# Emitting 32 of the 172 FP4 quantisation units in the projection phase instead of the attention phase

## The chip, the cores and the metric

One Trainium2 chip, 8 cores. Every core runs the same program on one of the 8 batch elements (2048 tokens of 1024 features); nothing passes between the cores. The metric is device time in microseconds (us) of the slowest core, lower is better.

A core has five engines with a queue of instructions each, worked off in order: PE (TensorE, matmul), VectorE (DVE in the rows), ScalarE (ACT), GpSimd (POOL) and SyncE (SP). In this kernel SP issues all loads and POOL all stores; neither computes.

## The reference, cut to what matters

A layernorm feeds two branches whose results are added to the input: hyperbolic attention, and a gated FFN whose activations and weights are all rounded to FP4 in blocks of 16.

```python
def fp4_quant_dequant(x):                 # blocks of 16 along the last dim
    scale = max(max|block| / 6, 1e-12)
    xn = block / scale
    q = GRID[searchsorted(MID, |xn|)] * sign(xn) * scale
def fp4_linear(x, w):
    return einsum('bsk,nk->bsn', fp4_quant_dequant(x), fp4_quant_dequant(w))

xn = layernorm(x)                                   # x: 8 x 2048 x 1024
Q, K = poincare_fully_connected(xn, z_q, b_q), poincare_fully_connected(xn, z_k, b_k)
V = xn @ w_v.T + b_v                                # 16 heads of 64
att = softmax(Q K^T / 8) V
h = silu(fp4_linear(xn, w_gate)) * fp4_linear(xn, w_up)     # 2816 wide
out = x + att + fp4_linear(h, w_down)
```

All arithmetic is float32. Each core quantises all three weight matrices (gate, up: 1024 x 2816; down: 2816 x 1024) and its own xn (1024 x 2048) for itself.

## The kernel before, in words

The program is written by hand through a small recorder (`P.op`): each operation is appended to one engine's list, and the recorder works out which semaphore counts it must wait for from the tiles it reads and writes. An engine runs its list in the order in which the source emits it. A wait on a DMA is a wait for the count that its semaphore will have when all DMAs emitted so far under the same name are done; all spills and the quantised stores share the name `sp`. `P.barrier()` lets all engines wait for everything.

There are a start (norms of the projection weights) and four phases, with a barrier between each.

**Phase 1, projections** (the loop over `tc`, 4 chunks of 512 tokens, counted 0 to 3). `p1_reps_xn` (L477) broadcasts the row statistics with four small matmuls and makes the chunk's normalised input `xn_t` (L495, L498). `proj_poincare` (L325) makes q: for each of 8 row blocks 8 matmuls (L336) into one of two PSUM banks, then a chain of steps that go back and forth between VectorE and ScalarE (L350 to L374), for two blocks at a time, ending in a column sum on PE (L380). The weights come over SP (L330), two tiles deep. The scaling of q at its end (`tail`: L408 to L410 on ScalarE, L412 and the reciprocal L414 on VectorE, a broadcast matmul L415 on PE, eight products L419 on VectorE, eight spills L423 on POOL) is deferred: it is emitted inside the k projection, behind its first two blocks of matmuls. Then `proj_poincare` makes k, `p1_xload` (L431) loads the next chunk's x, and `p1_v_wave` makes V in two waves of 8 steps (L515, weights over SP at L507); k's tail is emitted behind the second step of wave 0. Each wave ends in four evictions from PSUM by VectorE (L523, L529). Between the waves stands `p1_stats` (L438), the sums for the next chunk's layernorm, and behind wave 1 `p1_rows` (L450), a chain of short steps on single rows on VectorE and ScalarE that gives the statistics for the next `p1_reps_xn`. At the end of a chunk POOL spills `xn_t` (L555).

**Phase 2, attention** (4 chunks of 512 queries x 8 pairs of heads = 32 iterations). `load_pair` loads q and k of the next pair over SP (L685, L690). PE makes the scores (L707), ScalarE their exponentials (L717), PE the products with V (L724) into two PSUM banks. VectorE copies the banks out (L732, L736), and POOL moves a row of sums (L739). After 8 iterations the chunk is divided by its sums (L743 to L749) and spilled (L752).

Into this phase the quantisation is threaded: `emit_qtile` (L591) is one unit, a tile of 128 x 512 or 128 x 256 that is loaded over SP (L593, buffer `nx_in`), worked by 20 VectorE instructions (L596 to L652) and stored by POOL (L654) from buffer `nx_u`. The unit's write to `nx_u` (L611) waits until the store before has landed. There are 172 units in the list `qunits`: 32 of xn, then 48 of the gate, 48 of the up and 44 of the down weights. `per_iter` of them (rounded up: 6) are emitted at the head of each iteration, ahead of its matmuls and copies, until the list is empty.

**Phase 3** is the gated FFN from the quantised tensors in DRAM (L785, L791, quantising h on VectorE), **phase 4** the down projection and the sum (L897, L911, L915).

Of the kernel before, what the change touches and what calls it, by code (L numbers as in the profile page):

```python
# [141 lines left out]
def build(S=2048):  # L142
    assert S % 512 == 0
    NCH1 = S // 512
# [437 lines left out]
    nxin = b_scr[:, 0:512]  # L582
    nxt = b_scr[:, 512:1024]
    nxu = b_scr[:, 1024:1536]
    nxa = b_scr[:, 1536:2048]
    nxg = b_scr[:, 2048:2560]
    nxh = b_scr[:, 2560:3072]
    nxbm = b_ct[:, 0:32]
    nxsc = b_ct[:, 32:64]

    def emit_qtile(src, dst, r0, cs, W):  # L591
        nb = W // 16
        P.op(SY, lambda e: e.dma_start(  # L593
            out=nxin[:, 0:W], in_=src[r0:r0 + 128, cs:cs + W]),
            writes=["nx_in"], dma="xn0")
        P.op(VE, lambda e: e.transpose(nxt[:, 0:W], nxin[:, 0:W]),  # L596
             reads=["nx_in"], writes=["nx_t"])
        P.op(VE, lambda e: e.reduce_max(
            nxbm[:, 0:nb], nxt[:, 0:W].rearrange("p (b c) -> p b c", c=16),
            AX.X, apply_absolute_value=True),  # L600
            reads=["nx_t"], writes=["nx_bm"])
        P.op(VE, lambda e: e.tensor_scalar(nxsc[:, 0:nb], nxbm[:, 0:nb],
                                           1.0 / 6.0, 1e-12, A.mult, A.max),
             reads=["nx_bm"], writes=["nx_sc"])
        P.op(VE, lambda e: e.reciprocal(nxbm[:, 0:nb], nxsc[:, 0:nb]),
             reads=["nx_sc"], writes=["nx_bm"])
        scb = nxsc[:, 0:nb].rearrange("p (b o) -> p b o", o=1) \
            .broadcast_to([128, nb, 16])
        rcb = nxbm[:, 0:nb].rearrange("p (b o) -> p b o", o=1) \
            .broadcast_to([128, nb, 16])  # L610
        P.op(VE, lambda e: e.tensor_tensor(  # L611
            nxu[:, 0:W].rearrange("p (b c) -> p b c", c=16),
            nxt[:, 0:W].rearrange("p (b c) -> p b c", c=16), rcb, A.mult),
            reads=["nx_t", "nx_bm"], writes=["nx_u"])
        P.op(VE, lambda e: e.scalar_tensor_tensor(  # L615
            nxa[:, 0:W], nxu[:, 0:W], -1.0, nxu[:, 0:W], A.mult, A.max),
            reads=["nx_u"], writes=["nx_a"])
        P.op(VE, lambda e: e.tensor_scalar(nxg[:, 0:W], nxa[:, 0:W],  # L618
                                           0.25, None, A.is_gt),
             reads=["nx_a"], writes=["nx_g"])  # L620
        for th in (0.75, 1.25, 1.75):
            P.op(VE, lambda e, th=th: e.scalar_tensor_tensor(  # L622
                nxg[:, 0:W], nxa[:, 0:W], th, nxg[:, 0:W], A.is_gt, A.add),
                reads=["nx_a", "nx_g"], writes=["nx_g"])
        P.op(VE, lambda e: e.tensor_scalar(nxh[:, 0:W], nxa[:, 0:W],
                                           2.5, None, A.is_gt),
             reads=["nx_a"], writes=["nx_h"])
        P.op(VE, lambda e: e.scalar_tensor_tensor(  # L628
            nxh[:, 0:W], nxa[:, 0:W], 3.5, nxh[:, 0:W], A.is_gt, A.add),
            reads=["nx_a", "nx_h"], writes=["nx_h"])  # L630
        P.op(VE, lambda e: e.scalar_tensor_tensor(
            nxg[:, 0:W], nxg[:, 0:W], 0.5, nxh[:, 0:W], A.mult, A.add),
            reads=["nx_g", "nx_h"], writes=["nx_g"])
        P.op(VE, lambda e: e.tensor_scalar(nxh[:, 0:W], nxa[:, 0:W],
                                           5.0, None, A.is_gt),
             reads=["nx_a"], writes=["nx_h"])
        P.op(VE, lambda e: e.scalar_tensor_tensor(
            nxg[:, 0:W], nxh[:, 0:W], 2.0, nxg[:, 0:W], A.mult, A.add),
            reads=["nx_h", "nx_g"], writes=["nx_g"])
        P.op(VE, lambda e: e.tensor_tensor(  # L640
            nxt[:, 0:W].rearrange("p (b c) -> p b c", c=16),
            nxg[:, 0:W].rearrange("p (b c) -> p b c", c=16), scb, A.mult),
            reads=["nx_g", "nx_sc"], writes=["nx_t"])
        P.op(VE, lambda e: e.tensor_scalar(nxa[:, 0:W], nxu[:, 0:W],
                                           0.0, None, A.is_ge),
             reads=["nx_u"], writes=["nx_a"])
        P.op(VE, lambda e: e.tensor_mul(nxa[:, 0:W], nxa[:, 0:W], nxt[:, 0:W]),  # L647
             reads=["nx_a", "nx_t"], writes=["nx_a"])
        P.op(VE, lambda e: e.scalar_tensor_tensor(
            nxg[:, 0:W], nxa[:, 0:W], 2.0, nxt[:, 0:W], A.mult, A.subtract),  # L650
            reads=["nx_a", "nx_t"], writes=["nx_g"])
        P.op(VE, lambda e: e.transpose(nxu[:, 0:W], nxg[:, 0:W]),  # L652
             reads=["nx_g"], writes=["nx_u"])
        P.op(GP, lambda e: e.dma_start(  # L654
            out=dst[r0:r0 + 128, cs:cs + W], in_=nxu[:, 0:W]),
            reads=["nx_u"], dma="sp")

    qunits = []
    for tc in range(NCH1):
        for kt in range(KT):  # L660
            qunits.append((xn_sp, xq_sp, kt * 128, tc * 512, 512))
    for wsrc, wdst, R, C in [(wg_T, wqg_d, D, II), (wu_T, wqu_d, D, II),
                             (wd_T, wqd_d, II, D)]:
        for rt in range(R // 128):
            c0 = 0
            while c0 < C:
                W = min(512, C - c0)
                qunits.append((wsrc, wdst, rt * 128, c0, W))
                c0 += W
# [316 lines left out]
```

How the kernel before makes its waits and increments, by code:

```python
            def body(eng):  # L112
                for waits, fn, sem, inc in self.ops[name]:
                    for s in sorted(waits):
                        v = waits[s]
                        if hwm.get(s, -1) >= v:
                            continue
                        eng.wait_ge(sems[s], v)
                        hwm[s] = v
                    if fn is None:
                        if inc:
                            eng.nop(nofuse=True).then_inc(sems[sem], inc)
                        continue
                    fn(eng).then_inc(sems[sem], inc)
```

## Time and profile before

| | before |
|---|---|
| median of 3 runs | 6690.12 us (6675.49 to 7075.34) |
| the profiled execution: time | 6690.36 us |
| its span on the slowest core, first to last instruction | 6688.5 us |
| spans of the 8 cores | 6654.3 to 6688.5 us |
| busy, share of the span: PE / VectorE / ScalarE / POOL | 68% / 50% / 14% / 3% |
| start, to 190 us | 190 us |
| phase 1, 190 to 1462 us, a chunk | 1272 us, 311 to 329 us |
| phase 2, 1462 to 4534 us | 3072 us |
| phase 3, 4534 to 5891 us | 1357 us |
| phase 4, 5891 us to the end | 798 us |

A busy share is an average over the four phases, which have different limits, so a stage is read by itself: what each engine does in it, and what its idle time waits for. The granted clock of PE (PEclk) is a share of full speed, 2.4 GHz; 0.5 is its lower level of 1.2 GHz, and values between are means over a stretch. A row of the busy times by stage has the stretch, its length, the busy us (and number of instructions) of PE, of PE's weight loads, of DVE, ACT and POOL, then PEclk, the mean share of the DMA engines and the GB/s. In the order of time a row begins with its start and its length in us; a bracket behind a row is the engine's idle time before it and what released it. A float32 matmul of the source shows as two matmul instructions.

### The profile page before, as it was taken

The numbers are of one execution on the slowest core, as the hardware profiler recorded it, in microseconds if no ns is written. First come the engines' busy times: TensorE is split into PE (matmuls) and PEld (weight loads), VectorE is DVE, ScalarE is ACT, GpSimd is POOL, SyncE is SP. The second block draws the span as 40 slices with busy tenths as digits, with TensorE's granted clock in tenths as the row PEclk, the third lists the DMA queues.
The fourth block names the chain that finished last, engine by engine and source line by source line (L and its number), as shares of the span: only waits on it lengthen the run. The fifth ranks groups of instructions, "written<-read, shape, count | busy, mean of one in ns | idle before, by whom it ended". The sixth has DMA issues, their size and how long they took to land.

```text
span 6688.5 us, 46014 instructions; the slowest of 8 cores (6654.3 to 6688.5 us)
## 1 busy us (share of the span) xinstructions
PE 4523.5 (68%) x10500; PEld 1710.1 (26%) x10500; DVE 3341.8 (50%) x5022; ACT 956.4 (14%) x1732; POOL 224.2 (3%) x422
## 2 busy tenths in 40 slices
PE   4687878784554554544554354577999999877777
PEld 1122222221211111211211121223444444333333
DVE  0223232327777677766677767712776666610000
ACT  2222221221111111101111011120000000000000
POOL 0000000000000000000000000000000000000000
PEclk9888889887776776776776677788999999988888
DMA  1131313131111111111111111102111111023433
GB/s 51 44 103 52 113 54 107 51 104 49 40 49 45 47 46 47 45 40 52 42 42 46 47 46 48 48 18 85 35 34 36 38 38 38 26 99 121 124 118 110
DMA packets 186603, 397.55 MB, mean 59 GB/s; under 512 B 20833, under 2 KB 68065, under 8 KB 182514
## 3 DMA queue, kind: packets, MB, share of 16 engines
q1 hardware_dynamic: 155090, 286.46, 14.7%
q0 software_dynamic: 31264, 108.16, 4.3%
q8 instruction: 109, 1.79, 0.1%
q14 instruction: 140, 1.15, 0.1%
HBM read 286.41 MB, written 108.00 MB: 59 GB/s over the span
## 4 chain that ended last, share of the span: by engine, by line
PE 44%; DVE 30%; DMA 15%; issue 8%; ACT 2%; DVEq 1%; SPq 0%; POOLq 0%; ACTq 0%; PEldq 0%
PE psB L791 9%; PE psA L785 9%; PE psB L336 9%; DVE b_scr L622 5%; PE psA L897 4%; PE psB L897 4%; PE psA L515 3%; DMA wqu_d<-b_scr 3%; DMA wqg_d<-b_scr 2%; DMA wqd_d<-b_scr 2%; DMA out_fm<-b_scr 2%; DVE b_scr L615 2%; DVE b_scr L611 2%; DVE b_scr L628 2%; DVE b_scr L647 2%
## 5 line engine op out<-in xcount | busy, mean ns | idle before, releaser
L724 PE MATMUL psB<-b_x,b_vt 128*65 128x512 f32 x832 | 472.7, 652 | 1185.4 <-DVE b_xn L736 1185.4
L785 PE MATMUL psA<-b_vt,b_qk 128*128 128x512 f32 x1408 | 722.9, 595 | 70.2 <-DMA b_qk<-wqu_d 37.9
L791 PE MATMUL psB<-b_vt,b_qk 128*128 128x512 f32 x1408 | 722.4, 595 | 24.5 <-DVE b_xn L799 24.5
L336 PE MATMUL psB<-b_xn,b_pw 128*128 128x512 f32 x1024 | 583.1, 658 | 104.1 <-PE psB L336 33.6
L717 ACT ACTIVATE b_x<-psA 128x512 f32<-128x512 f32 x416 | 248.7, 598 | 2545.9 <-PE psA L707 2543.9
L707 PE MATMUL psA<-b_qk 64*128 64x512 f32 x2048 | 550.7, 634 | 16.9 <-DMA b_qk<-k_sp 11.6
L724 PEld LDWEIGHTS psB<-b_x,b_vt 128*65 128x65 f32 x832 | 121.6, 151 | 1460.6 <-issue 1460.6
L897 PE MATMUL psA<-b_vt,b_qk 128*128 128x512 f32 x704 | 332.6, 614 | 102.1 <-DMA b_qk<-wqd_d 55.9
L785 PEld LDWEIGHTS psA<-b_vt,b_qk 128*128 128x128 f32 x1408 | 266.5, 191 | 415.8 <-issue 415.8
L897 PE MATMUL psB<-b_vt,b_qk 128*128 128x512 f32 x704 | 330.2, 610 | 62.4 <-DVE b_scr L911 62.4
L622 DVE SCALAR_TENSOR_TENSOR b_scr<-b_scr 128x512 f32<-128x512 f32 x516 | 344.3, 667 | 54.7 <-DVE b_scr L618 0.9
L791 PEld LDWEIGHTS psB<-b_vt,b_qk 128*128 128x128 f32 x1408 | 266.6, 191 | 369.4 <-issue 369.4
L707 PEld LDWEIGHTS psA<-b_qk 64*128 64x128 f32 x2048 | 289.2, 188 | 280.1 <-issue 277.8
L911 DVE SCALAR_TENSOR_TENSOR b_scr<-psA,b_scr 128x512 f32<-128x512 f32 x16 | 11.1, 692 | 658.5 <-DMA b_scr<-at_sp 307.1
L611 DVE TENSOR_TENSOR b_scr<-b_scr,b_ct 128x512 f32<-128x512 f32 x172 | 114.8, 668 | 385.4 <-DMA wqu_d<-b_scr 102.8
L336 PEld LDWEIGHTS psB<-b_xn,b_pw 128*128 128x128 f32 x1024 | 162.0, 196 | 532.7 <-issue 532.7
L515 PE MATMUL psA<-b_pw,b_xn 128*128 128x512 f32 x512 | 241.7, 624 | 30.2 <-DMA b_pw<-wv_T 29.9
L724 PE MATMUL psB<-b_at,b_vt 128*65 128x512 f32 x512 | 261.5, 592 | 0.0
L799 DVE SCALAR_TENSOR_TENSOR b_xn<-psB,b_xn 128x2048 f32<-128x2048 f32 x22 | 50.4, 2292 | 412.9 <-ACT b_xn L797 412.9
L724 PE MATMUL psB<-b_qk,b_vt 128*65 128x512 f32 x384 | 232.4, 691 | 24.6 <-DVE b_xn L736 24.6
L745 PE MATMUL psA<-b_xn 16*128 16x512 f32 x64 | 65.3, 1122 | 253.5 <-DVE b_xn L743 227.1
L350 DVE SCALAR_TENSOR_TENSOR b_scr<-psB,b_sm,b_at 128x512 f32<-128x512 f32 x64 | 47.7, 750 | 330.5 <-PE psB L380 277.7
(159 smaller groups left out, 4914.7 us busy)
## 6 DMA issues: line engine op xcount, KB each, us to landing
b_qk<-wqd_d SPq DMA_DIRECT2D x88, 512.0 KB, 3.7
b_pw<-wv_T SPq DMA_DIRECT2D x64, 512.0 KB, 3.8
b_qk<-k_sp SPq DMA_DIRECT2D x128, 256.0 KB, 5.5
hq_sp<-b_qk POOLq DMA_DIRECT2D x22, 1024.0 KB, 4.2
b_vt<-hq_sp SPq DMA_DIRECT2D x88, 256.0 KB, 4.0
b_pw<-zq_t SPq DMA_DIRECT2D x40, 512.0 KB, 3.5
b_pw<-zk_t SPq DMA_DIRECT2D x40, 512.0 KB, 3.5
b_scr<-wd_T SPq DMA_DIRECT2D x44, 256.0 KB, 3.2
```

Source lines behind the costliest of these rows:

```text
L336: P.op(TE, lambda e, wb=wb, kt=kt, pv=pv: e.matmul(pv, wb[:, kt * 128:(kt + 1) * 128], xn_t[kt], start=(kt == 0), stop=(kt == KT - 1)), re ...
L515: e.matmul(pvv, xn_t[kt][:, tt * 128:(tt + 1) * 128], wb[:, nh2 * 512:(nh2 + 1) * 512], start=(kt == 0), stop=(kt == KT - 1)),
L611: P.op(VE, lambda e: e.tensor_tensor(nxu[:, 0:W].rearrange("p (b c) -> p b c", c=16), nxt[:, 0:W].rearrange("p (b c) -> p b c", c=16), rcb ...
L615: P.op(VE, lambda e: e.scalar_tensor_tensor(nxa[:, 0:W], nxu[:, 0:W], -1.0, nxu[:, 0:W], A.mult, A.max), reads=["nx_u"], writes=["nx_a"])
L622: P.op(VE, lambda e, th=th: e.scalar_tensor_tensor(nxg[:, 0:W], nxa[:, 0:W], th, nxg[:, 0:W], A.is_gt, A.add), reads=["nx_a", "nx_g"], wri ...
L628: P.op(VE, lambda e: e.scalar_tensor_tensor(nxh[:, 0:W], nxa[:, 0:W], 3.5, nxh[:, 0:W], A.is_gt, A.add), reads=["nx_a", "nx_h"], writes=[" ...
L707: P.op(TE, lambda e, hp=hp, tk=tk, par=par, bank=bank: e.matmul(psA[:, bank * 512:(bank + 1) * 512], K2buf[hp % 2][par * 64:(par + 1) * 64 ...
L717: P.op(SC, lambda e, tk=tk, par=par, bank=bank: e.activation(Et[par][tk], psA[:, bank * 512:(bank + 1) * 512], AF.Exp, scale=0.125), reads ...
L724: P.op(TE, lambda e, hp=hp, tk=tk, par=par: e.matmul(psB[0:65, par * 512:(par + 1) * 512], vt_t[tk][:, (2 * hp + par) * 65:(2 * hp + par) ...
L785: P.op(TE, lambda e, m=m, kt=kt, n=n: e.matmul(psA[:, n * 512:(n + 1) * 512], wgbuf[m % 2][:, kt * 128:(kt + 1) * 128], xq_t[kt][:, n * 51 ...
L791: P.op(TE, lambda e, m=m, kt=kt, n=n: e.matmul(psB[:, n * 512:(n + 1) * 512], wubuf[m % 2][:, kt * 128:(kt + 1) * 128], xq_t[kt][:, n * 51 ...
L897: P.op(TE, lambda e, kt=kt, m=m, pp=pp: e.matmul(pp[:, (m % 4) * 512:(m % 4) * 512 + 512], wdbuf[kt % 2][:, m * 128:(m + 1) * 128], hqbuf[kt],
```

## The change

`emit_qtile` moves ahead of phase 1, and its buffers, its tile names and the semaphore name of its load become parameters. The list of the 140 weight units (`_qw`) is made first. The first 8 x `NCH1` = 32 of them (all from the gate matrix: 27 of 128 x 512 and 5 of 128 x 256) are emitted in phase 1, two at each of four places in a chunk, from a set of buffers of their own (`p1q_slots`, in free parts of `b_at` and `b_ct`; one tile per step, so not double-buffered) and with their own load semaphore `pq0`. Their stores use `sp` as before. The other 108 weight units stay in phase 2, now ahead of the 32 units of xn, and `per_iter` is worked out from 140 units: 5.

Called A to D in what follows: A behind q (ahead of k with q's tail), B behind `p1_xload` (ahead of V wave 0 with k's tail), C behind `p1_stats` (ahead of V wave 1), D behind V wave 1 (ahead of `p1_rows`).

```diff
+    def emit_qtile(src, dst, r0, cs, W, SL=None, NM="nx_", ch="xn0"):
+        nb = W // 16
+        if SL is None:
+            _in, _t, _u, _a, _g, _h = nxin, nxt, nxu, nxa, nxg, nxh
+            _bm, _sc = nxbm, nxsc
+        else:
+            _in, _t, _u, _a, _g, _h, _bm, _sc = SL
...
+        P.op(SY, lambda e: e.dma_start(
+            out=_in[:, 0:W], in_=src[r0:r0 + 128, cs:cs + W]),
+            writes=[K_in], dma=ch)
+        P.op(VE, lambda e: e.transpose(_t[:, 0:W], _in[:, 0:W]),
+             reads=[K_in], writes=[K_t])
...
+        P.op(VE, lambda e: e.transpose(_u[:, 0:W], _g[:, 0:W]),
+             reads=[K_g], writes=[K_u])
+        P.op(GP, lambda e: e.dma_start(
+            out=dst[r0:r0 + 128, cs:cs + W], in_=_u[:, 0:W]),
+            reads=[K_u], dma="sp")
+    _qw = []
+    for _wsrc, _wdst, _R, _C in [(wg_T, wqg_d, D, II), (wu_T, wqu_d, D, II),
+                                 (wd_T, wqd_d, II, D)]:
...
+    N_P1Q = min(8 * NCH1, len(_qw))
+    _qw_p1 = _qw[:N_P1Q]
+    _qw_rest = _qw[N_P1Q:]
+    p1q_slots = (b_at[:, 5120:5632], b_at[:, 5632:6144], b_at[:, 6144:6656],
+                 b_at[:, 6656:7168], b_at[:, 7168:7680], b_at[:, 7680:8192],
+                 b_ct[:, 64:96], b_ct[:, 96:128])
+    p1q_next = [0]
+
+    def p1_qunit(n=1):
+        for _ in range(n):
+            if p1q_next[0] < len(_qw_p1):
+                emit_qtile(*_qw_p1[p1q_next[0]], SL=p1q_slots, NM="pq_",
+                           ch="pq0")
+                p1q_next[0] += 1
...
         tq_tail = proj_poincare("q", zq_t, 0, q_sp, tcs)
+        p1_qunit(2)
         tk_tail = proj_poincare("k", zk_t, 32, k_sp, tcs, tail_hook=tq_tail)
         if tc + 1 < NCH1:
             p1_xload(tc + 1)
+        p1_qunit(2)
         p1_v_wave(tc, 0, hook=tk_tail)
         if tc + 1 < NCH1:
             p1_stats()
+        p1_qunit(2)
         p1_v_wave(tc, 1)
+        p1_qunit(2)
         if tc + 1 < NCH1:
             p1_rows()
...
-    qunits = []
+    qunits = list(_qw_rest)
     for tc in range(NCH1):
         for kt in range(KT):
             qunits.append((xn_sp, xq_sp, kt * 128, tc * 512, 512))
-    for wsrc, wdst, R, C in [(wg_T, wqg_d, D, II), (wu_T, wqu_d, D, II),
-                             (wd_T, wqd_d, II, D)]:
...
     per_iter = (len(qunits) + NC2 * 8 - 1) // (NC2 * 8)
```

## Rows read from the trace of the kernel before

**Rows 1.** Busy time by stage: a chunk of phase 1, then phase 2.
```profile
836.00:1151.00 315.00, 248.39 (x459) 71.03 (x457) 89.34 (x125) 74.67 (x126) 12.87 (x24) 0.89 0.26 80
1462.00:4534.00 3072.00, 1583.62 (x4160) 599.03 (x4160) 2060.53 (x3604) 526.57 (x1024) 143.42 (x268) 0.73 0.15 45
```

**Rows 2.** Order of time, VectorE, phase 2: units' first steps (start, length, engine).
```profile
2033.18 0.67 DVE L596 STREAM_TRANSPOSE b_scr<-b_scr 128x512 f32<-128x512 f32 x1
...
2049.10 0.67 DVE L596 STREAM_TRANSPOSE b_scr<-b_scr 128x512 f32<-128x512 f32 x1
...
2069.43 0.69 DVE L596 STREAM_TRANSPOSE b_scr<-b_scr 128x512 f32<-128x512 f32 x1
...
2082.95 0.40 DVE L596 STREAM_TRANSPOSE b_scr<-b_scr 128x256 f32<-128x256 f32 x1
...
2094.73 0.67 DVE L596 STREAM_TRANSPOSE b_scr<-b_scr 128x512 f32<-128x512 f32 x1
```

**Rows 3.** Order of time, POOL: the sums' moves that end iterations 27 to 31.
```profile
4199.73 0.51 POOL L739 DMA_DIRECT2D b_xn<-b_xn  x1 [3.90 <-DVE b_xn L736]
...
4300.21 0.51 POOL L739 DMA_DIRECT2D b_xn<-b_xn  x1 [3.90 <-DVE b_xn L736]
...
4369.93 0.51 POOL L739 DMA_DIRECT2D b_xn<-b_xn  x1 [3.89 <-DVE b_xn L736]
...
4402.99 0.49 POOL L739 DMA_DIRECT2D b_xn<-b_xn  x1 [29.74 <-DVE b_xn L736]
...
4447.45 0.48 POOL L739 DMA_DIRECT2D b_xn<-b_xn  x1 [41.19 <-DVE b_xn L736]
```

**Rows 4.** Order of time, PE: the first product with V in an iteration.
```profile
2066.78 1.94 PE L724 MATMUL psB<-b_x,b_vt 128*65 128x512 f32 x2 [49.97 <-DVE b_xn L736]
```

**Rows 5.** Order of time, VectorE, chunk 2 of phase 1, between q and k.
```profile
960.70 0.69 DVE L374 TENSOR_TENSOR b_qk<-b_x 128x512 f32<-128x512 f32 x1
...
967.66 3.34 DVE L414 RECIPROCAL b_at<-b_at 1x512 f32<-1x512 f32 x1
987.12 4.87 DVE L419 TENSOR_TENSOR b_qk<-b_qk,psA 128x512 f32<-128x512 f32 x8 [16.12 <-PE psA L415]
```

**Rows 6.** Order of time, PE, the same place.
```profile
965.57 2.08 PE L336 MATMUL psB<-b_xn,b_pw 128*128 128x512 f32 x2
...
985.89 1.12 PE L415 MATMUL psA<-b_at,b_sm 1*128 1x512 f32 x2
```

**Rows 7.** Order of time, VectorE, the same chunk: the last step of k's chain.
```profile
1069.11 0.69 DVE L374 TENSOR_TENSOR b_qk<-b_x 128x512 f32<-128x512 f32 x1
```

**Rows 8.** Order of time, PE, V wave 0, up to the statistics.
```profile
1073.85 7.13 PE L515 MATMUL psA<-b_pw,b_xn 128*128 128x512 f32 x16
...
1081.96 3.70 PE L515 MATMUL psA<-b_pw,b_xn 128*128 128x512 f32 x8
...
1095.05 10.03 PE L515 MATMUL psA<-b_pw,b_xn 128*128 128x512 f32 x16 [5.17 <-DMA b_pw<-wv_T]
...
1112.75 1.02 PE L442 MATMUL psB<-b_x,b_sm 128*1 128x512 f32 x2
```

**Rows 9.** Order of time, VectorE: evictions of wave 1, chunks 1, 3.
```profile
840.23 0.69 DVE L529 SCALAR_TENSOR_TENSOR b_vt<-psA,b_sm 128x512 f32<-128x512 f32 x1 [42.47 <-PE psA L515]
...
842.80 0.69 DVE L529 SCALAR_TENSOR_TENSOR b_vt<-psA,b_sm 128x512 f32<-128x512 f32 x1 [0.17 <-DVE b_vt L529]
843.41 0.67 DVE L451 TENSOR_SCALAR b_at<-psB 1x512 f32<-1x512 f32 x1
...
1456.35 0.69 DVE L529 SCALAR_TENSOR_TENSOR b_vt<-psA,b_sm 128x512 f32<-128x512 f32 x1 [27.57 <-PE psA L515]
```

**Rows 10.** DMA issues by line: count, KB each, median us from issue to landing.
```profile
b_pw<-wv_T SPq DMA_DIRECT2D x64, 512.0 KB, 3.8
...
wqg_d<-b_scr POOLq DMA_DIRECT2D x40, 256.0 KB, 3.9
...
xn_sp<-b_xn POOLq DMA_DIRECT2D x32, 256.0 KB, 9.6
```

More of the change, by code:

```diff
@@ L294, in build @@
     P.barrier()
+    nxin = b_scr[:, 0:512]
+    nxt = b_scr[:, 512:1024]
+    nxu = b_scr[:, 1024:1536]
+    nxa = b_scr[:, 1536:2048]
+    nxg = b_scr[:, 2048:2560]
+    nxh = b_scr[:, 2560:3072]
+    nxbm = b_ct[:, 0:32]
+    nxsc = b_ct[:, 32:64]
+    def emit_qtile(src, dst, r0, cs, W, SL=None, NM="nx_", ch="xn0"):
[5 more added lines that the diff above has]
+            _in, _t, _u, _a, _g, _h, _bm, _sc = SL
+        K_in, K_t, K_u, K_a, K_g, K_h, K_bm, K_sc = (
+            NM + "in", NM + "t", NM + "u", NM + "a", NM + "g", NM + "h",
+            NM + "bm", NM + "sc")
+        P.op(SY, lambda e: e.dma_start(
[3 more added lines that the diff above has]
+             reads=[K_in], writes=[K_t])
+        P.op(VE, lambda e: e.reduce_max(
+            _bm[:, 0:nb], _t[:, 0:W].rearrange("p (b c) -> p b c", c=16),
+            AX.X, apply_absolute_value=True),
+            reads=[K_t], writes=[K_bm])
+        P.op(VE, lambda e: e.tensor_scalar(_sc[:, 0:nb], _bm[:, 0:nb],
+                                           1.0 / 6.0, 1e-12, A.mult, A.max),
+             reads=[K_bm], writes=[K_sc])
+        P.op(VE, lambda e: e.reciprocal(_bm[:, 0:nb], _sc[:, 0:nb]),
+             reads=[K_sc], writes=[K_bm])
+        scb = _sc[:, 0:nb].rearrange("p (b o) -> p b o", o=1) \
+            .broadcast_to([128, nb, 16])
+        rcb = _bm[:, 0:nb].rearrange("p (b o) -> p b o", o=1) \
+            .broadcast_to([128, nb, 16])
+        P.op(VE, lambda e: e.tensor_tensor(
+            _u[:, 0:W].rearrange("p (b c) -> p b c", c=16),
+            _t[:, 0:W].rearrange("p (b c) -> p b c", c=16), rcb, A.mult),
+            reads=[K_t, K_bm], writes=[K_u])
+        P.op(VE, lambda e: e.scalar_tensor_tensor(
+            _a[:, 0:W], _u[:, 0:W], -1.0, _u[:, 0:W], A.mult, A.max),
+            reads=[K_u], writes=[K_a])
+        P.op(VE, lambda e: e.tensor_scalar(_g[:, 0:W], _a[:, 0:W],
+                                           0.25, None, A.is_gt),
+             reads=[K_a], writes=[K_g])
+        for th in (0.75, 1.25, 1.75):
+            P.op(VE, lambda e, th=th: e.scalar_tensor_tensor(
+                _g[:, 0:W], _a[:, 0:W], th, _g[:, 0:W], A.is_gt, A.add),
+                reads=[K_a, K_g], writes=[K_g])
+        P.op(VE, lambda e: e.tensor_scalar(_h[:, 0:W], _a[:, 0:W],
+                                           2.5, None, A.is_gt),
+             reads=[K_a], writes=[K_h])
+        P.op(VE, lambda e: e.scalar_tensor_tensor(
+            _h[:, 0:W], _a[:, 0:W], 3.5, _h[:, 0:W], A.is_gt, A.add),
+            reads=[K_a, K_h], writes=[K_h])
+        P.op(VE, lambda e: e.scalar_tensor_tensor(
+            _g[:, 0:W], _g[:, 0:W], 0.5, _h[:, 0:W], A.mult, A.add),
+            reads=[K_g, K_h], writes=[K_g])
+        P.op(VE, lambda e: e.tensor_scalar(_h[:, 0:W], _a[:, 0:W],
+                                           5.0, None, A.is_gt),
+             reads=[K_a], writes=[K_h])
+        P.op(VE, lambda e: e.scalar_tensor_tensor(
+            _g[:, 0:W], _h[:, 0:W], 2.0, _g[:, 0:W], A.mult, A.add),
+            reads=[K_h, K_g], writes=[K_g])
+        P.op(VE, lambda e: e.tensor_tensor(
+            _t[:, 0:W].rearrange("p (b c) -> p b c", c=16),
+            _g[:, 0:W].rearrange("p (b c) -> p b c", c=16), scb, A.mult),
+            reads=[K_g, K_sc], writes=[K_t])
+        P.op(VE, lambda e: e.tensor_scalar(_a[:, 0:W], _u[:, 0:W],
+                                           0.0, None, A.is_ge),
+             reads=[K_u], writes=[K_a])
+        P.op(VE, lambda e: e.tensor_mul(_a[:, 0:W], _a[:, 0:W], _t[:, 0:W]),
+             reads=[K_a, K_t], writes=[K_a])
+        P.op(VE, lambda e: e.scalar_tensor_tensor(
+            _g[:, 0:W], _a[:, 0:W], 2.0, _t[:, 0:W], A.mult, A.subtract),
+            reads=[K_a, K_t], writes=[K_g])
+        P.op(VE, lambda e: e.transpose(_u[:, 0:W], _g[:, 0:W]),
[3 more added lines that the diff above has]
+            reads=[K_u], dma="sp")
@@ new lines, in build @@
+    _qw = []
+    for _wsrc, _wdst, _R, _C in [(wg_T, wqg_d, D, II), (wu_T, wqu_d, D, II),
+                                 (wd_T, wqd_d, II, D)]:
+        for _rt in range(_R // 128):
+            _c0 = 0
+            while _c0 < _C:
+                _W = min(512, _C - _c0)
+                _qw.append((_wsrc, _wdst, _rt * 128, _c0, _W))
+                _c0 += _W
+    N_P1Q = min(8 * NCH1, len(_qw))
[4 more added lines that the diff above has]
+                 b_ct[:, 64:96], b_ct[:, 96:128])
@@ L580, in build @@
          writes=["sel"], dma="cc")
[L582 to L656, printed above, removed]
@@ L661, in build @@
             qunits.append((xn_sp, xq_sp, kt * 128, tc * 512, 512))
-    for wsrc, wdst, R, C in [(wg_T, wqg_d, D, II), (wu_T, wqu_d, D, II),
-                             (wd_T, wqd_d, II, D)]:
[L664 to L669, printed above, removed]
     per_iter = (len(qunits) + NC2 * 8 - 1) // (NC2 * 8)
```

## The prediction

> **What bounds the kernel now.** I read the busy times by stage first, then the order of time of each engine inside phase 2 and phase 1. Phase 2 (attention) is the long stage: 3072 us, in which PE is busy 1584 us and VectorE 2061 us [rows 1]. VectorE is the pace there, although it is not busy all the time. In its order of time one wide quantisation unit (128x512) follows the next after 15.92 us (2033.18 to 2049.10). The first unit behind the attention copies takes 13.52 us (2069.43 to 2082.95), because no store of another unit is in its way; the narrow one behind it (128x256) takes 11.78 us [rows 2]. An iteration (one pair of heads) with six wide units takes 100.5 us, the one with the last four units 69.7, the two without units 33.1 and 44.5 [rows 3]. In such an iteration PE idles 50.0 us before it may start its next probabilities-times-V product, because the copy that frees its PSUM bank (L736) stands behind six units in VectorE's queue [rows 4]. So an iteration with units costs what its units cost; PE needs only about 50.
>
> Phase 1 (projections) is different. A chunk of it lasts 315 us, PE is busy 248 of them and VectorE 89 [rows 1]. VectorE idles much, but its short steps stand in a chain with ScalarE and PE, so what counts is where an idle stretch lies.
>
> **What the change does.** There are 140 weight units and 32 of xn. 32 weight units (8 in each of 4 chunks, in pairs at four places A to D) go to phase 1; of them 27 are wide, 5 narrow. 140 units remain in phase 2, and the planner's quota falls from 6 to 5 an iteration: 28 iterations with five units, then four with none (before: 28 with six, one with four, three with none).
>
> **Phase 2 gives.** In 28 iterations one unit with its store wait leaves: 28 x 15.92 = 446 us, less 5 x (15.92 - 11.78) = 21 for the narrow ones: 425 us [rows 2]. At the end, 69.7 + 33.1 + 44.5 (+ the last 44.5) becomes 33.1 and three times 44.5: 25 us [rows 3]. Together 450. Five units and the copies are 100.5 - 15.9 = 84.6 us, still 35 above PE's 50, so VectorE stays the pace. The two bounds: 425 if the end gives nothing, 450 as it stands.
>
> **Phase 1 pays, place by place.** A pair of wide units is 13.52 + 15.92 = 29.4 us on VectorE [rows 2]. On SP each unit's load waits until the unit before it has been transposed, and weight loads queue behind it. On POOL its store stands ahead of the q, k and xn spills emitted later.
>
> *A, between q and k.* VectorE ends q's last chain at 961.4 and is next needed for q's tail: reciprocal (3.34) at 967.66, then eight products (L419) from 987.12 [rows 5]. They wait for PE, which runs k's first 32 matmuls from 965.57 and comes to the broadcast (L415) at 985.89 [rows 6]. So 25 us of idle lie here. With the pair VectorE is free at 961.4 + 29.4 = 990.8, the tail's add and reciprocal take 3.9, the broadcast 1.2 to 2: the products start near 996.5 instead of 987.1. The k weights are also late, since SP holds them behind the second unit's load until 962; landing 3.8 us later [rows 10] (a wv load's time, the same size) they delay PE by about 2 us, which hides under the pair. I take 10 us. Bounds: 5 (all but the tail hides), 29.4 (nothing does).
>
> *B, between k and V.* VectorE ends k's chain at 1069.8 [rows 7]. PE starts V at 1073.85, and after two steps of it executes the k tail's broadcast; the third step runs at 1081.96 and the wave ends at 1112.75, with a 5.17 us wait for a wv load on the way [rows 8]. With the pair the tail starts at 1099.2, its reciprocal ends at 1103, and PE, in order, is held at the broadcast until about 1105.5: 23.5 us late. What comes back: the next two weight tiles have landed by then, and the xn spill no longer follows the k spill at once, so part of the 5.17 us goes; but PE comes back from a pause, and 16 matmuls after one took 10.03 us instead of 7.13 [rows 8]. I take 21. Bounds: 12 and 29.4.
>
> *C, between the two V waves.* VectorE idles 42.5 us between the evictions of wave 0 and wave 1 [rows 9], and 29.4 fit. The wv loads of wave 1 wait for the first transpose of the pair, but the statistics of the next chunk keep PE at work meanwhile. So nothing in three chunks. In the last chunk there are no statistics: the idle stretch is 27.6 us [rows 9], and the first wv load comes after four evictions, a transpose and 3.8 us of landing: 7 us, once. Bounds: 0 and 5 a chunk, from what SP may hold.
>
> *D, after wave 1.* The row statistics (L451) follow the last eviction without a gap, 842.80 and 843.41 [rows 9], and everything of the next chunk hangs on them: no cover, 29.4 us in every chunk. The xn spill now stands behind both stores on POOL; in the first three chunks it lands under the row chain (L451 to the new xn), in the last the barrier waits for it, about 9.6 us [rows 10]. Bounds: 27 and 33.
>
> A chunk pays 10 + 21 + 0 + 29.4 = 60.4, four pay 242, the last 17 more. Three of the narrow units fall into exposed places (B, A, D): 3 x 4.1 = 12 less. Sum 247 us.
>
> **Sum.** The profiled execution took 6690.4 us, of which the span is 6688.5, and the median of the runs shown is 6690.1, so it stands for them. 6690.4 - 450 + 247 = 6487 us, 3.0% faster.
>
> **A rule against it.** In phase 2, where little else moves, a unit's store lands after 3.9 us; the xn spill, issued right behind the k spill and beside wv loads, after 9.6 [rows 10]. The Trainium skill (DMA: Bandwidth & Descriptors, section Issuing engines are not separate DMA queues) says that transfers started from SP and from POOL run on the same 16 engines and interleave; by it the loads and stores of the 32 units put into phase 1 are slowed by its weight loads and slow them. Whether the trace agrees is open, as it shows no unit in phase 1. By phase 2's landing the sum is 6487; by the spill's it is the first rival.
>
> **Rivals.**
>
> 1. *The stores collide in phase 1.* Each pair's second unit waits for the first one's store; at 9.6 instead of 3.9 that is 5.7 us a pair, 16 pairs, 91 us: 6578, within 2%. For it: the spill's row. Against: the pairs of A and D run where hardly any spill is in flight. Chance 0.10.
> 2. *A and B lie bare.* If the k and V weights, held on SP, come so late that PE's matmuls do not overlap the pair, A and B cost 29.4 each: 4 x (19.4 + 8.4) = 111 more: 6598, within 2%. Against: PE's stretch in A is 20 us and has 30 to fit in. Chance 0.06.
> 3. *More is covered.* A at 5 and B at 12, since tails and waits overlap better: 4 x 14 = 56 less: 6431, faster. Chance 0.09.
> 4. *SP decides, and it is slower.* Every second load of a pair waits on VectorE with all weight loads behind it. If at each of the 16 places PE restarts only after the pair and a crowded landing (29.4 + 9.6 = 39 us), phase 1 pays 624 and the time is 6690 + 624 - 450 = 6864. It is slower by over 2% from 584 us of cost on, 36.5 us a place. Against: the loads wait only for the pair's first transpose, not for its end, and C has 42 us of room. Chance 0.03.
> 5. *Phase 2 does not follow.* If PE, idle a third of each iteration, stayed at 1.2 GHz, its 50 us would be up to twice that and take over from the 84.6; with 90 us an iteration gives 10.5 instead of 15.9, 294 instead of 425 in all, and the time is 6618. Against: the idle share shrinks, and PE already makes its work in 50 us from a standing start. Chance 0.02.
>
> **How the numbers follow.** My case has 0.70 and lies between 6435 and 6556. A change within about 2% (134 us; 6556 to 6824) is what a measurement of this kernel can tell from none. Faster: 0.70 + 0.09 = 0.79; within: 0.10 + 0.06 + 0.02 = 0.18; slower 0.03. The range 6430 to 6580 holds my case, most of rival 1 and half of rival 3: 0.80. Its upper end is the sum with 93 us more, so nearly six more microseconds in each of the 16 places; its lower end is rival 3.
>
> **What the next profile would show.** Phase 2 near 2620 us, iterations with five wide units at 84 to 85, four PE-paced ones at the end, PE's idle stretch before the product near 35 us. Phase 1's chunk near 375 us, with L451 about 29 us after the last eviction, the q products 9 to 10 us later against q's last chain, PE held about 20 us at the k tail's broadcast, and no new PE gap at the wave 1 start. Wrong would be: unit pairs in phase 1 well over 29.4 us (rival 1), k or V matmuls that start only after the pair (2, 4), or iterations of phase 2 that stay above 90 us (5).

## The result and the profile after

| | before | after |
|---|---|---|
| median time | 6690.12 us (3 runs) | 6462.54 us (8 runs, lowest 6443.82) |
| the profiled execution: time | 6690.36 us | 6457.54 us |
| spans of the 8 cores in it | 6654.3 to 6688.5 us | 6427.7 to 6455.9 us |
| phase 1, from the first row statistics to phase 2's first load, median core | 1248 us | 1482 us |
| phase 2, from there to phase 3's first load, median core | 3062 us | 2603 us |

The changed kernel takes 0.966 of the time before (95% interval 0.964 to 0.968): 3.4% faster, 6462.5 us where 6487 were forecast. As some executions had one die running slower whatever the kernel (six of the ten runs of the kernel before, whose median over all ten is 6926 us, and one of the eight of this one), the ratio is that of the runs without it, and the experiments below are compared by the median of the cores' spans on dies without it: **6667 us before** (dies from 6657 to 6694) **and 6440 us after** (6432 to 6454), some 20 us below the slowest core.

The busy times by stage, of the changed kernel: phase 1, phase 2, one chunk of phase 1. The columns are those of [rows 1].
```profile
190.00:1693.00 1503.00, 1016.83 (x1840) 292.87 (x1840) 708.26 (x1140) 298.48 (x504) 68.97 (x128) 0.84 0.24 76
1693.00:4303.00 2610.00, 1578.87 (x4160) 598.52 (x4160) 1708.70 (x2964) 526.48 (x1024) 126.08 (x236) 0.77 0.15 47
577.00:954.00 377.00, 250.80 (x460) 72.47 (x460) 183.77 (x295) 74.72 (x126) 17.22 (x32) 0.84 0.25 78
```
Against [rows 1] PE's busy time is nearly the same in both. VectorE has 352 us less in phase 2 and 94 more in the chunk, and the chunk is 62 us longer than that of before: two thirds of the added work show in its length.

The order of time of POOL, changed kernel: moves of sums that end iterations, the counterpart of [rows 3]. The last two iterations with units, then the four without.
```profile
3922.55 0.51 POOL L768 DMA_DIRECT2D b_xn<-b_xn  x1 [4.19 <-DVE b_xn L765]
...
4009.02 0.51 POOL L768 DMA_DIRECT2D b_xn<-b_xn  x1 [4.22 <-DVE b_xn L765]
...
4093.58 0.51 POOL L768 DMA_DIRECT2D b_xn<-b_xn  x1 [4.20 <-DVE b_xn L765]
...
4126.52 0.49 POOL L768 DMA_DIRECT2D b_xn<-b_xn  x1 [29.56 <-DVE b_xn L765]
...
4260.14 0.48 POOL L768 DMA_DIRECT2D b_xn<-b_xn  x1 [40.29 <-DVE b_xn L765]
```
An iteration with five wide units takes 84.6 to 86.5 us, and the four PE-paced ones at the end (no units, so PE sets their length) 166.6 together (4093.58 to 4260.14) instead of the 191.7 of the last four before, the first of which still had four units.

The order of time of VectorE, changed kernel, chunk 1 of phase 1: place A (700 to 734), the end of B (841), place D (925 to 954). L318 is a unit's first step and L333 the one that waits for the store before; L521 to L528 are a tail; L638 is an eviction of a V wave; L560 is the row statistics.
```profile
699.48 0.69 DVE L483 TENSOR_TENSOR b_qk<-b_x 128x512 f32<-128x512 f32 x1
700.09 0.70 DVE L318 STREAM_TRANSPOSE b_at<-b_at 128x512 f32<-128x512 f32 x1
...
713.58 0.67 DVE L318 STREAM_TRANSPOSE b_at<-b_at 128x512 f32<-128x512 f32 x1
...
716.69 0.69 DVE L333 TENSOR_TENSOR b_at<-b_at,b_ct 128x512 f32<-128x512 f32 x1 [0.91 <-DMA wqg_d<-b_at]
...
727.82 0.37 DVE L521 TENSOR_SCALAR b_at<-b_at 1x512 f32<-1x512 f32 x1
...
733.93 4.87 DVE L528 TENSOR_TENSOR b_qk<-b_qk,psA 128x512 f32<-128x512 f32 x8 [2.29 <-PE psA L524]
...
841.03 0.37 DVE L521 TENSOR_SCALAR b_at<-b_at 1x512 f32<-1x512 f32 x1
...
925.58 0.69 DVE L638 SCALAR_TENSOR_TENSOR b_vt<-psA,b_sm 128x512 f32<-128x512 f32 x1 [0.17 <-DVE b_vt L638]
926.19 0.70 DVE L318 STREAM_TRANSPOSE b_at<-b_at 128x512 f32<-128x512 f32 x1
...
953.87 0.64 DVE L560 TENSOR_SCALAR b_at<-psB 1x512 f32<-1x512 f32 x1
```
The order of time of PE, the same chunk: the broadcasts of the q tail and of the k tail (L524), the step of V wave 0 behind the latter.
```profile
731.78 2.04 PE L524 MATMUL psA<-b_at,b_sm 1*128 1x512 f32 x2 [7.23 <-DVE b_at L523]
...
845.00 2.04 PE L524 MATMUL psB<-b_at,b_sm 1*128 1x512 f32 x2 [16.16 <-DVE b_at L523]
...
860.64 9.38 PE L624 MATMUL psA<-b_pw,b_xn 128*128 128x512 f32 x16 [4.27 <-DMA b_pw<-wv_T]
```
This pair of units takes 27.7 us (700.09 to 727.82), and its second unit waits only 0.9 us for the first one's store. In A PE is held 7.2 us, at the k tail's broadcast 16.2 (the pair there has a narrow unit; 17.5 to 18.8 in the other chunks, medians of the eight cores), and D's pair stands bare between the last eviction and the statistics (27.7 us).

The DMA issues of the changed kernel: count, KB each, median us from issue to landing, as in [rows 10].
```profile
xn_sp<-b_xn POOLq DMA_DIRECT2D x32, 256.0 KB, 3.8
...
wqg_d<-b_at POOLq DMA_DIRECT2D x27, 256.0 KB, 2.4
...
wqd_d<-b_scr POOLq DMA_DIRECT2D x44, 256.0 KB, 3.9
```
Phase 1's stores (from `b_at`) land in 2.4 us, phase 2's (from `b_scr`) still take 3.9, and the xn spill went from 9.6 to 3.8. The median hides a spread: of phase 1's wide stores on the eight cores, 133 have no load in flight beside them and land in 2.3 us (median), 83 have one and take 2.7, up to 5.6. In phase 2 it is the other way round: 808 wide stores have a load beside them and take 4.0, 224 have none and take 2.3.

### The profile page after: what moved, and what is told of

The parts are those of the page before. It is cut to its first block, busy times and chain, and to the rows that moved or that the text cites. A ratio compares the mean times of both kernels' runs of the same rounds, so it can differ in the third digit from the quotient of the medians.

```text
span 6455.9 us, 45985 instructions; the slowest of 8 cores (6427.7 to 6455.9 us)
## 1 busy us (share of the span) xinstructions
PE 4537.2 (70%) x10500; PEld 1715.6 (27%) x10500; DVE 3340.5 (52%) x5022; ACT 956.7 (15%) x1732; POOL 224.2 (3%) x422
## 4 chain that ended last, share of the span: by engine, by line
PE 44%; DVE 31%; DMA 14%; issue 8%; ACT 2%; DVEq 1%; SPq 0%; POOLq 0%; POOL 0%; ACTq 0%; PEldq 0%
PE psB L820 9%; PE psA L814 9%; PE psB L445 8%; DVE b_scr L344 4%; PE psA L926 4%; PE psB L926 4%; DMA wqd_d<-b_scr 2%; DMA wqu_d<-b_scr 2%; PE psA L624 2%; DMA out_fm<-b_scr 2%; DMA xq_sp<-b_scr 2%; PE psB L753 2%; DVE b_scr L350 1%; DVE b_scr L359 1%; DVE b_scr L369 1%
## 5 line engine op out<-in xcount | busy, mean ns | idle before, releaser
L344 DVE SCALAR_TENSOR_TENSOR b_scr<-b_scr 128x512 f32<-128x512 f32 (+1 forms) x420 | 281.9, 671 | 44.0 <-DVE b_scr L344 0.5
L333 DVE TENSOR_TENSOR b_scr<-b_scr,b_ct 128x512 f32<-128x512 f32 (+1 forms) x140 | 94.0, 671 | 293.5 <-DMA wqu_d<-b_scr 93.2
```

Of the source, the lines that this page charges most:

```text
L333: P.op(VE, lambda e: e.tensor_tensor(_u[:, 0:W].rearrange("p (b c) -> p b c", c=16), _t[:, 0:W].rearrange("p (b c) -> p b c", c=16), rcb, ...
L344: P.op(VE, lambda e, th=th: e.scalar_tensor_tensor(_g[:, 0:W], _a[:, 0:W], th, _g[:, 0:W], A.is_gt, A.add), reads=[K_a, K_g], writes=[K_g])
```

## The experiments

**One place left out at a time, then all four.** Theory: the places cost differently, by what hides the pair. Rival: a pair costs the same wherever it stands, by its VectorE work. The units of one place (or of all) are left out, and their tiles are copied unquantised at the start, which takes up to 11 us there.

```diff
-        p1_qunit(2)
+        p1_qunit(2, on=False)
```

> The changed kernel (about 6460 us) without the 8 units at place A; their tiles of the gate matrix are copied unquantised in the start phase instead, so the gate matrix is not fully quantised here. Theory (a place costs what of its pair is not covered by VectorE's own idle time): A costs 8 to 10 us a chunk, so about 36 us less, near 6425. Rival (units in phase 1 cost the same wherever they stand, through SP's queue and the shared DMA engines, 233 us over four places): about 58 us less, near 6402.

> The changed kernel without the 8 units at place B (tiles copied unquantised in the start phase). Theory: B costs 18 to 23 us a chunk, since PE is held at the k tail's broadcast: about 82 us less, near 6378. Rival (same cost everywhere): 58 us less, near 6402.

> The changed kernel without the 8 units at place C (tiles copied unquantised in the start phase). Theory: C lies under 42 us of idle time and costs only what SP holds back, 2 us a chunk and 7 in the last: about 12 us less, near 6448. Rival (same cost everywhere): 58 us less, near 6402.

> The changed kernel without the 8 units at place D (tiles copied unquantised in the start phase). Theory: D has no cover at all, 27.5 us a chunk and some 10 more before the barrier in the last: about 118 us less, near 6342. Rival (same cost everywhere): 58 us less, near 6402.

> The changed kernel without any unit in phase 1; phase 2 keeps its 140 units, five an iteration. The 32 tiles are copied unquantised in the start phase, so the gate matrix is not fully quantised. This is phase 2's gain alone. By the prediction's sum (450 us) 6690 - 450 = 6240; by the trace of the changed kernel (phase 2 shorter by 465) 6225. If units in phase 1 also disturbed something outside the places, the four places left out singly would not add up to what this kernel saves against the changed one (about 235).

| left out | time, us | against 6440 | phase 1 against 1482 |
|---|---|---|---|
| A | 6410 | -31 | -34 |
| B | 6351 | -89 | -86 |
| C | 6441 | 0 | -7 |
| D | 6356 | -85 | -92 |
| all | 6221 | -219 | -236 |

The four are far apart, so the rival falls; in the time, C cannot be told from nothing. In phase 1 they add up to 219 of the 236. Without any, phase 1 is back at 1246 us and phase 2 is 2613: the gain of phase 2 alone is the 446 us between 6667 and 6221, and some 10 more if the copies at the start are counted off.

D misses its 118 by 33, in phase 1 by 26. Between the last eviction and the statistics 27.7 us did go (24 where the pair has a narrow unit), as expected; but V wave 1, between the two groups of evictions, became longer, from 46 us to 50 to 54 in the first three chunks. The order of time of PE and of POOL in the kernel without D:
```profile
902.68 9.57 PE L634 MATMUL psA<-b_pw,b_xn 128*128 128x512 f32 x16 [4.17 <-DMA b_pw<-wv_T]
```
```profile
891.40 0.54 POOL L385 DMA_DIRECT2D wqg_d<-b_at  x1 [13.69 <-DVE b_vt L642]
891.93 4.25 POOL L678 DMA_DIRECT2D xn_sp<-b_xn  x8
```
Without D's stores ahead of it on POOL, the xn spill (2 MB) goes out behind C's second store, at 891.93, into the weight loads of wave 1, and PE waits 4.2 us for one of them. PE's waits for weights in wave 1 of the first three chunks are 5.7 to 6.3 us there and 0.9 to 2.6 in the changed kernel (medians of the eight cores), where D's stores hold the spill back until the wave is over. So place D costs 27 us bare, and against a kernel without D it gives some 6 of them back.

**Phase 2's store and the next load.** A unit's store (POOL) and the load of the unit after the next (SP) go out 0.2 us apart, as one waits for a unit's last step and the other for the first step of the next. In order of time, POOL and SP of the changed kernel:
```profile
1997.24 0.54 POOL L376 DMA_DIRECT2D wqu_d<-b_scr  x1 [15.26 <-DVE b_scr L374]
```
```profile
1997.44 0.33 SPq L315 DMA_DIRECT2D b_scr<-wu_T  x1
```
Theory: the two slow each other. The edit lets the load also wait for the unit's first write to `nx_u`, which comes when that store has landed.

```diff
+            reads=([NM + "mk"] if SL is None else []),
             writes=[K_in], dma=ch)
...
-            reads=[K_t, K_bm], writes=[K_u])
+            reads=[K_t, K_bm],
+            writes=[K_u] + ([NM + "mk"] if SL is None else []))
```

> The changed kernel, whole computation. In phase 2 the load of a unit waits until the unit before it has made its first write to nx_u, that is until the store before that has landed; so a store no longer shares the DMA engines with the next unit's load, which is still 9 us early. Theory (stores take 3.9 us in phase 2 and 2.4 in phase 1 because in phase 2 the next load is issued 0.2 us after the store): landing falls to about 2.4, the wait of each of 112 units by 1.5 us, near 6460 - 168 = 6290. Rival (stores in phase 2 are slow for another reason: buffer, POOL or the attention's own traffic): within 15 us of 6460.

6281 us (ratio to before 0.946, interval 0.935 to 0.958), phase 2 from 2603 to 2443. Of this kernel the DMA issues and, grouped by line in phase 2, the step that waits for the store (busy, mean ns of one | idle time before):
```profile
wqd_d<-b_scr POOLq DMA_DIRECT2D x44, 256.0 KB, 2.3
```
```profile
L334 DVE TENSOR_TENSOR b_scr<-b_scr,b_ct 128x512 f32<-128x512 f32 (+1 forms) x140 | 94.0, 672 | 133.7 <-DMA wqd_d<-b_scr 40.2 <-DMA wqu_d<-b_scr 39.2 <-DMA xq_sp<-b_scr 33.4
```
The landing falls from 3.9 to 2.3 us, and 160 of 293 us of waiting with it. Within the changed kernel's own trace the stores divide the same way: 4.0 us with a load in flight, 2.3 without. The Trainium skill (DMA: Bandwidth & Descriptors, section Issuing engines are not separate DMA queues) says that transfers started from different engines' queues share the same DMA engines; the trace agrees, with 3.9 us beside the load and 2.3 without.

**The wait itself taken away.** Two `nx_u` buffers in turn, each with a store semaphore of its own.

```diff
+        st_sem = "sp"
+        if SL is None:
+            uh = nxu_n[0] % 2
+            nxu_n[0] += 1
+            _u = (nxu, nxu_b)[uh]
+            K_u = NM + "u" + str(uh)
+            st_sem = "su" + str(uh)
...
-            reads=[K_u], dma="sp")
+            reads=[K_u], dma=st_sem)
```

> The changed kernel, whole computation. In phase 2 nx_u has a second buffer (free columns of b_ct) and the two have store semaphores of their own, so a unit no longer waits for the store of the one before. Theory (phase 2 is paced by VectorE's queue, waits included): each of 112 units loses its wait of 2.5 us, near 6460 - 280 = 6180, iterations with five units at 73 us. Rival (PE or SP takes over as pace below 84 us): less than 100 us saved, iterations above 80.

6093 us (ratio 0.914, 0.910 to 0.918): 347 less where 280 were expected, 343 of them in phase 2. VectorE in phase 2 grouped by line, first the changed kernel: the step behind the store, and the copy of the attention output.
```profile
L333 DVE TENSOR_TENSOR b_scr<-b_scr,b_ct 128x512 f32<-128x512 f32 (+1 forms) x140 | 94.0, 671 | 293.5 <-DMA wqu_d<-b_scr 93.2 <-DMA wqd_d<-b_scr 89.8 <-DMA xq_sp<-b_scr 71.2
...
L761 DVE COPY b_at<-psB 64x512 f32<-64x512 f32 x64 | 43.7, 683 | 213.1 <-PE psB L753 148.7 <-DMA wqd_d<-b_scr 27.4 <-DMA xq_sp<-b_scr 23.5
```
Then the kernel with two buffers.
```profile
L342 DVE TENSOR_TENSOR b_scr<-b_scr,b_ct 128x512 f32<-128x512 f32 x70 | 48.5, 693 | 7.6 <-DVE b_ct L336 0.7
L342 DVE TENSOR_TENSOR b_ct<-b_scr,b_ct 128x512 f32<-128x512 f32 (+1 forms) x70 | 45.5, 651 | 7.4 <-DVE b_ct L336 0.2
...
L770 DVE COPY b_at<-psB 64x512 f32<-64x512 f32 x64 | 43.6, 680 | 150.5 <-PE psB L762 148.7
```
The step's idle time falls by 293.5 - 15.0 = 278.5 us, which was expected. The other 62.6 are the copy's: it waited for quantised stores that it has nothing to do with. `at_t`, which it writes, is spilled under the name `sp` too, and a wait on a name is a wait for all that was emitted under it. 278.5 + 62.6 = 341.

**Phase 2's units spread evenly**, 4 or 5 to each of the 32 iterations, so that none is without.

```diff
-            for _ in range(per_iter):
+            it = ch * 8 + hp
+            for _ in range(len(qunits) * (it + 1) // (NC2 * 8)
+                           - len(qunits) * it // (NC2 * 8)):
```

> The changed kernel, whole computation. The 140 units of phase 2 are spread over all 32 iterations (four or five each) instead of five in 28 and none in the last four. Theory (PE needs 45 to 50 us an iteration and this work is hidden only in iterations with units): the four PE-paced iterations (167 us) become 4 x 4.4 units' share, the whole phase 140 units and 32 times the copies: 4 x 5 units move, four iterations' copies stay; near 6460 - 150 = 6310. Rival (units are the pace everywhere, where they stand does not matter): within 20 us of 6460.

Phase 2 takes 2456 to 2463 us on the eight cores of the trace, 144 less; the time, 6304 us, 136 less, rests on one die of one run. The PE-paced iterations at the end were room that the quota of 5 left empty.

**Place B behind the k tail.** What of B's cost is VectorE's order, what is SP's?

```diff
-        p1_qunit(2)
-        p1_v_wave(tc, 0, hook=tk_tail)
+        def tk_hook(tk_tail=tk_tail):
+            tk_tail()
+            p1_qunit(2)
+
+        p1_v_wave(tc, 0, hook=tk_hook)
```

> The changed kernel with one edit: the two quantisations of place B stand behind the k tail (inside V wave 0, ahead of its third weight step) instead of ahead of wave 0. They run on the same VectorE with the same loads and stores; only their place in the orders of VectorE and SP differs. THEORY (what B costs is VectorE's order: TensorE waits at the k tail's broadcast because VectorE does the two units before the row reciprocal that the broadcast needs, and then wave 0 runs bare): with the units behind the k products, wave 0's matmuls run beside them, and 45 to 70 us of B's 89 come back: near 6385 against 6440 for the changed kernel. Not all of it, because the second unit's load now stands in SP's order behind the k products and ahead of wave 0's later weight loads. RIVAL (what B costs is SP: the units' loads hold wave 0's weight loads, wherever they stand): 15 us back at most, 6425 to 6450.

6403 us, 37 less: between the two. From k's last chain step to the k products it is 13 us again (34 to 36 in the changed kernel, 30 with a narrow unit), as in the kernel before, so PE's hold at the broadcast was VectorE's order and all of it went. But from there to the evictions of wave 0 it is now 38 to 42 us instead of about 27. SP, PE and VectorE there, in order of time:
```profile
792.00 0.81 SPq L616 DMA_DIRECT2D b_pw<-wv_T  x2
792.96 28.58 SPq L315 DMA_DIRECT2D b_at<-wg_T  x2
821.69 26.25 SPq L616 DMA_DIRECT2D b_pw<-wv_T  x6
```
```profile
814.41 1.12 PE L524 MATMUL psB<-b_at,b_sm 1*128 1x512 f32 x2
830.28 9.62 PE L624 MATMUL psA<-b_pw,b_xn 128*128 128x512 f32 x16 [14.76 <-DMA b_pw<-wv_T]
```
```profile
829.20 0.69 DVE L333 TENSOR_TENSOR b_at<-b_at,b_ct 128x512 f32<-128x512 f32 x1 [6.54 <-DMA k_sp<-b_qk]
```
The second unit's load waits on SP until VectorE has transposed the first (821), V's third weight tile stands behind it, and PE waits 14.8 us for that tile. The unit itself waits 6.5 us for the k spill, again through the shared name. So B's 22 us a chunk were VectorE's order, and the move turned more than half of them into a wait behind SP.

**All of phase 1's units in VectorE's idle stretches.** Cut into single steps: 13 behind each of the first three pairs of blocks of both projections, 20 behind the q tail's reciprocal, 30 behind the k tail, 32 ahead of wave 1, none at D. Loads go out one unit ahead into two buffers, the stores have a name of their own.

```diff
+            if b0 + 2 < MT:
+                p1_step(13)
...
+            if proj == "q":
+                p1_step(20)
...
                 hook()
+                p1_step(30)
...
             p1_stats()
+        p1_step(32)
         p1_v_wave(tc, 1)
```

> The changed kernel with phase 1's 32 units cut into single VectorE steps and put where VectorE idles: 13 steps behind each of the first three pairs of the q and the k projection, 20 in the q tail behind the row reciprocal, 30 behind the k tail in wave 0, 32 ahead of wave 1; loads go out one unit ahead into one of two buffers, and the stores have a semaphore of their own. Phase 2 is that of the changed kernel. THEORY (phase 1 pays for the units only where TensorE's next work stands behind them in VectorE's order; the work itself fits into VectorE's idle time, 1247 us of phase 1 with VectorE busy for about half): phase 1 goes from 1482 back to 1250 to 1270 us, and the time from 6440 to about 6215 to 6240. RIVAL (the units cost phase 1 their time wherever they stand, through the chains that they delay step by step, or through SP and the DMAs): less than 100 us back, above 6340.

6256 us, 184 less (ratio to before 0.938, 0.932 to 0.945); phase 1 takes 1303 us with VectorE as busy as in the changed kernel (706 us). The projections (98 and 83 us), both tails (26 and 13) and the way to the statistics (3.2) have the lengths of the kernel before. What is left over 1248 us lies in the V waves, 8 to 11 us a chunk in wave 0 and 4 to 8 in wave 1 of the first three chunks. PE and SP in wave 0:
```profile
776.30 1.12 PE L551 MATMUL psB<-b_at,b_sm 1*128 1x512 f32 x2
793.47 9.00 PE L654 MATMUL psA<-b_pw,b_xn 128*128 128x512 f32 x16 [16.05 <-DMA b_pw<-wv_T]
```
```profile
754.37 1.30 SPq L317 DMA_DIRECT2D b_at<-wg_T  x1
784.48 0.33 SPq L317 DMA_DIRECT2D b_ct<-wg_T  x1
784.96 25.52 SPq L646 DMA_DIRECT2D b_pw<-wv_T  x6
```
A unit's load waits for its buffer until 784, the weight tile stands behind it again, PE waits 16 us. Wave 1 has the xn spill beside its loads, as without D (a 4.4 us wait). So VectorE has room for all 32 units, and by these rows the remaining 55 us are SP's order and the spill; a version in which those loads go out elsewhere was not tried. The edit also gives the stores a name of their own: in phase 1 of the changed kernel the second units of the pairs wait 24 us in all for the first ones' stores, so about that much of the 184 can be due to the name.

**Together**: threaded units, two buffers, even spread.

> The changed kernel with three edits together: phase 1's units threaded into VectorE's idle time as in the run before, phase 2's quantised tiles written to two buffers in turn with semaphores of their own (so a unit doesn't wait for the store of the one before, nor the attention copies for any), and phase 2's 140 units spread evenly, 4 or 5 to an iteration over all 32. THEORY (the three gains lie in different places and add): 6440 less 225, less 343, less some 110 to 140 of the even spread: 5730 to 5770. RIVAL (phase 2's gains overlap: without the stores' waits an iteration is near another bound, and spreading gives less): 5800 to 5870.

5782 us, 658 below the changed kernel, and 0.865 of the time before (0.863 to 0.867). Phase 1 gives 178, phase 2 (2121 us) 482, near the 343 + 144 of the single edits: they add, and phase 2 has not met another bound. The total is 12 to 52 below the 670 to 710 expected, as threading alone gave 184 where 225 were counted. In phase 2 of this kernel, PE's product with V, grouped by line:
```profile
L790 PE MATMUL psB<-b_x,b_vt 128*65 128x512 f32 x832 | 467.2, 645 | 287.4 <-DVE b_xn L802 287.4
```
PE still waits for VectorE's copies there, 287 us instead of 766 in the changed kernel.

**The kernel before with two buffers.** What is the move worth if the waits are gone?

```diff
-    N_P1Q = min(8 * NCH1, len(_qw))
+    N_P1Q = 0
```

This edit stands on the kernel with two buffers and brings all 172 units back to phase 2.

> The kernel before, so with all 172 units in phase 2, and one edit: the tiles are written to two buffers in turn, with semaphores of their own. It asks what the change to phase 1 is still worth once phase 2's units no longer wait for stores. THEORY (what a unit costs phase 2 is its VectorE work plus the wait; without the wait 13.6 us are left of 16): 6667 less 172 times 2.0, less the 63 that the copies and evictions waited: 6255 to 6300, which leaves the change 160 to 205 us of its 227, as the same edit on the changed kernel gave 6093. RIVAL (without the waits phase 2 is bound by ScalarE's exponentials or TensorE and units no longer count): near 6100, so that the change is worth nothing then.

6248 us, 419 below the kernel before and a little below the range expected, with phase 2 at 2640. Against 6093 the move is worth 155 us then, not 227: part of its gain came from waits that two buffers remove without it.

## What the prediction had right, and the step that failed

The path was right: VectorE's units pace phase 2, and in phase 1 a pair costs what its place leaves uncovered. What failed is the size of two terms, the price of a pair in phase 1 and the gain of the iterations with units in phase 2. Both erred to the same side, and together they are the 29 us between 6487 and the 6458 of the profiled execution.

*The pair in phase 1, 13.52 + 15.92 = 29.4 us.* This term carried phase 2's store wait of 2.4 us into phase 1. A wide pair measured 27.7 us at D, 27.8 to 28.4 at A and 27.8 to 31.2 at B. The wait for the first unit's store is 0.5 to 1.5 us at A and D and 0.9 to 4.0 at B and C, on average 1.5, since most stores there have no load in flight beside them. A wait at B, in order of time on VectorE, with the store that it waits for (4.9 us to landing) on POOL:
```profile
1202.88 0.69 DVE L333 TENSOR_TENSOR b_at<-b_at,b_ct 128x512 f32<-128x512 f32 x1 [3.46 <-DMA wqg_d<-b_at]
```
```profile
1197.83 0.54 POOL L376 DMA_DIRECT2D wqg_d<-b_at  x1 [92.00 <-DVE b_at L374]
```
Phase 1 paid 233 us in the profiled executions (235 in the median core) where 247 were forecast: A some 6, B 3 and D 7 less, C 3 more. By place, from the chunks' segments on VectorE, medians of the eight cores:

| step | forecast a chunk | measured | the reason given |
|---|---|---|---|
| A | 10 | 8.1 to 9.0 (4.1 with the narrow unit) | held: PE's 32 matmuls cover two thirds of the pair |
| B | 21 | k products 20.9 to 22.6 later (17.2 with the narrow unit), wave 0 up to 3.6 shorter | held; 89 us in all without it, 37 back by the move alone |
| C | 0, last 7 | 0 to 1, last 8.3 | held |
| D | 29.4 | 27.7 (24.0 with the narrow unit) | held: bare, but the pair is shorter |
| last spill | 9.6, once | 9.2 (10.1 behind the pair, 0.9 before) | size met, reason not |

The last spill is luck in part. Its 9.6 us were the landing of the kernel before; here a spill lands in 3.8, but eight of them are issued one behind the other, in 4.25 us, after D's last store, and the last of them has to land. In order of time, POOL and SP at the end of phase 1:
```profile
1682.51 0.54 POOL L376 DMA_DIRECT2D wqg_d<-b_at  x1 [13.68 <-DVE b_at L374]
1683.04 4.25 POOL L668 DMA_DIRECT2D xn_sp<-b_xn  x8
```
```profile
1693.63 0.33 SPq L692 DMA_DIRECT2D b_xn<-sel  x1
```
That D's stores spare wave 1 the spill was not in the forecast; the spill was counted as hidden under the row chain only.

*Phase 2 gives 450.* In the two profiled executions it gave 465: the end 25.2 (25 forecast), the iterations with units 440, where 28 x 15.92 less the narrow units made 425. Of the 15 more, 9 lie in the first iteration: from the phase's first load to its first move of sums it takes 88.0 us, 113.1 before, where one unit of 15.92 was counted; 3.5 of the 9 are a first load that lands earlier, the cause of the rest stays open. The other 6 are the price of a wide unit with its wait, 16.1 us over 27 iterations, where one pair of starts was read [rows 2].

*The rivals.* Rival 1 (stores collide in phase 1) came true in a small part: at B the first store of a pair takes 3.4 us (median) and up to 5.4. But the waits for it are 24 us over the 16 pairs, where the forecast counted 16 x 2.4 = 38 and the rival 16 x 8.1 = 130. It is in phase 2 that most stores have a load beside them (808 of 1032), and there the late load showed the collision. Rivals 2 and 4 fall by the q products at A, 8 to 9 us late and not 29.4, and 4 by C as well. Rival 3 asked A at 5 and B at 12; neither was. Rival 5 falls by phase 2's iterations of 84.6 to 86.5 us, with PE busy 1579 us at a granted clock of 0.77, and 1584 at 0.73 before [rows 1].

## What to carry to other kernels

Work moved into another phase costs what stands behind it in its engine's order, not its length: the same pair cost about 0, 8, 21 and 28 us at four places, and cut into steps in the idle stretches nearly nothing on VectorE. Look then for the second queue that it enters: a load that waits for a buffer holds every weight load behind it. And before moving work out of a phase, see what of its price is waiting: two buffers gave the kernel before 419 us, the move 227, and the buffers took a third of the move's worth with them.

## What the runs showed of the hardware

A 256 KB store takes 2.3 us to land by itself and 3.9 with a 256 KB load issued 0.2 us later; as the next unit waits for it, this cost 160 us in phase 2. A semaphore shared by unrelated DMAs cost another 63 us, in the copies that waited for the units' stores.
